# Three heads in one column tile of the values' matmuls, with zero-padded stationaries and one normalisation an image

**Profile.** One profiled execution on the slowest core, in us unless ns is written; L12 is line 12 of the kernel. 1 busy time (PEld: TensorE's weight loads), 2 busy tenths in 40 slices (PEclk: granted clock), 3 DMA queues, 4 the chain that ended last, 5 costly groups with the idle time before them and its releaser, 6 DMA issues.

```text
span 2473.9 us, 74238 instructions
## 1 busy us (share of the span) xinstructions
PE 2354.3 (95%) x24588; PEld 1640.1 (66%) x24588; DVE 1738.6 (70%) x6315; ACT 1438.0 (58%) x2650; POOL 1028.2 (42%) x1456
## 2 busy tenths in 40 slices
PE   5899999999999999999999999999999299999998
PEld 5566666666666666666666666666664188888887
DVE  1677777777777777777777777777775366666664
ACT  0577776777777677777776777777776022222221
POOL 3023343433333343333333433333432566666665
PEclk9899999999999999999999999999999599999999
DMA  4222222222222222222222222222210277676664
GB/s 121 58 56 64 67 76 71 64 65 65 64 64 76 72 63 66 65 64 70 69 73 63 66 65 63 65 71 76 64 46 16 85 205 220 212 216 216 217 213 136
DMA packets 165777, 232.95 MB, mean 94 GB/s; under 512 B 70497, under 2 KB 115486, under 8 KB 165489
## 3 DMA queue, kind: packets, MB, share of 16 engines
q1 hardware_dynamic: 131120, 173.11, 25.3%
q0 software_dynamic: 34368, 55.99, 6.6%
HBM read 171.65 MB, written 56.91 MB: 92 GB/s over the span
## 4 chain that ended last, share of the span: by engine, by line
PE 71%; issue 13%; POOL 11%; DVE 3%; ACT 0%; POOLq 0%; DMA 0%; DVEq 0%; ACTq 0%
PE job_bank L969 16%; PE pv_bank L1036 13%; PE pair_ps L1019 10%; PE pv_bank L1032 9%; POOL out L575 8%; PE job_bank L1060 6%; PE job_bank L1044 6%; PE job_bank L994 5%; PE pair_ps L1011 2%; POOL gate L573 1%; PE job_bank L982 1%; PE job_bank L1053 1%; DVE normed L725 1%; POOL sorted_rows L556 1%; PE pair_ps L943 0%
## 5 line engine op out<-in xcount | busy, mean ns | idle before, releaser
L608 ACT ACTIVATE probs<-pair_ps 128x546 f32<-128x546 f32 x1536 | 878.7, 624 | 414.5 <-PE pair_ps L1019 413.7
L556 POOL DMA_INDIRECT sorted_rows<-rows,place x384 | 404.0, 1052 | 104.9 <-issue 104.6
L969 PE MATMUL job_bank<-w_patch_sb,x_sb 128*128 128x196 f32 x2304 | 432.9, 338 | 8.4 <-DVE h L689 8.4
L1036 PE MATMUL pv_bank<-probs,v 128*9 128x273 f32 x6144 | 426.7, 394 | 0.0
L969 PEld LDWEIGHTS job_bank<-w_patch_sb,x_sb 128*128 128x128 f32 x2304 | 380.8, 192 | 38.3 <-issue 28.3
L629 ACT ACTIVATE hidden<-pair_ps,w_sb 96x256 f32<-96x256 f32 x280 | 116.5, 465 | 425.8 <-PE pair_ps L1120 425.8
L553 POOL TENSOR_TENSOR gate<-zero 1x1 f32<-1x1 f32 x128 | 31.7, 248 | 781.7 <-DVE place L826 776.8
L575 POOL DMA_INDIRECT out<-o_sb,in_sb x280 | 278.0, 993 | 111.0 <-issue 111.0
L1019 PE MATMUL pair_ps<-qb_T,qa_T 32*128 32x273 f16 x3072 | 314.4, 281 | 5.1 <-ACT probs L608 4.4
L1036 PEld LDWEIGHTS pv_bank<-probs,v 128*9 128x9 f32 x6144 | 172.5, 91 | 176.1 <-issue 2.2
L1120 PE MATMUL pair_ps<-turned,w_sb 96*96 96x256 f32 x1120 | 266.6, 381 | 0.0
(11 more groups left out here) (152 smaller groups left out, 3353.6 us busy)
## 6 DMA issues: line engine op xcount, KB each, us to landing
x_sb<-pieces SPq DMA_DIRECT2D x192, 384.0 KB, 3.2
w_sb<-experts SPq DMA_DIRECT2D x140, 336.9 KB, 3.4
in_sb<-sorted_rows SPq DMA_DIRECT2D x140, 200.0 KB, 2.6
v_rest<-v SPq DMA_DIRECT2D x512, 1.6 KB
txt_T_sb<-txt_T SPq DMA_DIRECT2D x64, 115.5 KB, 2.1
h<-txt SPq DMA_DIRECT2D x128, 48.0 KB
sorted_rows<-rows,place POOLq DMA_INDIRECT x384, 2.9
out<-o_sb,in_sb POOLq DMA_INDIRECT x280, 3.5
```

Of the source, the lines that this page charges most:

```text
L556: pool.indirect_dma_start(sorted_rows, bass.IndirectOffsetOnAxis(place[0:n, s, t:t + 1], 0), rows[0:n, s, t, :], None).then_inc(scattered[ ...
L608: act.activation(out_, src, ACT.Exp, scale=DK ** -0.5).then_inc(exp_done, 1)
L969: ins = pe.matmul(bank[:, at:at + E4], x_sb[:, q % X_SLOTS, k], w_patch_sb[:, k, :], start=k == 0, stop=k == KP - 1)
L1036: ins = pe.matmul(pv_bank[32 * g:32 * g + DK + 1, 0:T], v[:, img.slot, c, HG * j + g, :], probs[:, half, g, c, :], start=False, stop=c == 1)
```

**Timings so far.**

| what | before |
|---|---|
| median of 3 runs | 2475.65 us (2473.52 to 2475.98) |
| profiled execution | 2475.75 us, span 2473.9 us |
| PE busy | 2354.3 us (95%) |
| VectorE (DVE) busy | 1738.6 us (70%) |
| ScalarE (ACT) busy | 1438.0 us (58%) |
| GpSimd (POOL) busy | 1028.2 us (42%) |
| 300 to 1800 us: PE, DVE, ACT busy | 1486.44, 1142.62, 1073.70 of 1500 us |
| granted TensorE clock, 300 to 1800 us | 1.00 |

**Task.**

```python
h = concat(patches @ W.T + b + pos, txt)                 # (128, 273, 192)
xs = layernorm(h)[..., :96]
q = (cos(xs) * cos(theta)).reshape(B, S, 12, 8).transpose(0, 2, 1, 3)
probs = softmax(einsum('bhsd,bhtd->bhst', q, q) / sqrt(8))
attn = einsum('bhst,bhtd->bhsd', probs, q)               # back to (B, S, 96)
h = h + attn @ W_combine.T
h = h + ffn(layernorm(h))    # ffn: argmax expert of 4, gelu(x w1 + b1) w2 + b2, plus x
```

**Patch.** The values of one head now lie in windows of 32 columns that are zero but for the head's 8 columns and its ones. Head 4j + c (j from 0 to 2, c from 0 to 3) is multiplied through a window that starts 9j columns early, so that its result lands in columns 9j to 9j + 8 of column tile c, and zeros are added to the other heads of that tile. All twelve heads of an image so accumulate in one bank. The 17 remaining keys of the three heads of a column tile are stacked on 96 partitions and take one matmul a column tile. There is one copy to o_T, one set of three transposes and one normalisation an image; the two units s0 and s1 hold six small matmuls each, and both exponentials of them go over 96 partitions. The order of the columns q is permuted to fit (theta on the host, the normed values on VectorE), v lies in the space of w_sb, and all order lists are new.

```diff
@@ order lists
-PE_ORDER = ("s0:0 s1:0 qbT:1 norm0:-1 rank:-6 s2:0 s3:0 pv2:-1 s4:0 s5:0 norm1:-1 patch0:4 com1:-2 s6:0 s7:0 "
-            "patch1:4 qaT:1 zt:4 s8:0 s9:0 pv0:0 s10:0 s11:0 patch2:4 s12:0 s13:0 pv1:0 s0:1 s1:1 norm2:-1 qbT:2 "
-            "norm0:0 s2:1 s3:1 pv2:0 s4:1 s5:1 com0:-2 attnT:-1 norm1:0 s6:1 s7:1 pv0:1 s8:1 s9:1 qaT:2 com1:-1 "
-            "norm2:0 s10:1 s11:1 com0:-1 attnT:0 s12:1 s13:1 pv1:1").split()
+PE_ORDER = ("s0:0 s1:0 pv2:-1 s2:0 s3:0 qaT:1 qbT:1 patch0:4 s4:0 s5:0 norm:-1 patch1:4 s6:0 s7:0 attnT:-2 zt:4 "
+            "s8:0 s9:0 pv0:0 s10:0 s11:0 patch2:4 s12:0 s13:0 pv1:0 s0:1 s1:1 pv2:0 s2:1 s3:1 com0:-2 com1:-2 "
+            "s4:1 s5:1 qbT:2 qaT:2 attnT:-1 s6:1 s7:1 pv0:1 s8:1 s9:1 com1:-1 rank:-4 norm:0 s10:1 s11:1 pv1:1 "
+            "s12:1 s13:1 com0:-1").split()
-ACT_ORDER = ("s0:0 s1:0 s2:0 s3:0 s4:0 s5:0 cos:2 s6:0 s7:0 pv2:-1 s8:0 s9:0 s10:0 s11:0 pv0:0 s12:0 s13:0 s0:1 "
-            "s1:1 pv1:0 s2:1 s3:1 s4:1 s5:1 pv2:0 s6:1 s7:1 s8:1 s9:1 pv0:1 s10:1 s11:1 s12:1 s13:1 pv1:1").split()
+ACT_ORDER = ("s0:0 s1:0 copy:-1 s2:0 s3:0 cos:2 s4:0 s5:0 s6:0 s7:0 s8:0 s9:0 s10:0 s11:0 s12:0 s13:0 s0:1 s1:1 "
+            "s2:1 s3:1 copy:0 s4:1 s5:1 s6:1 s7:1 s8:1 s9:1 s10:1 s11:1 s12:1 s13:1").split()
...
@@ memory
-        v = sb("v", [128, SLOTS, NT, NH, DK + 1])
-        v_rest = sb("v_rest", [128, SLOTS, NG, 128])
+        v_rest = sb("v_rest", [128, SLOTS, HG, 32])
...
+        v = w_sb[:].rearrange("p s c -> p (s c)")[:, 0:SLOTS * NT * NH * 32].rearrange(
+            "p (s t h x) -> p s t h x", s=SLOTS, t=NT, h=NH)
...
@@ ScalarE: exponentials of s0 and s1, and the copy
-                        act.wait_ge(pv_done, img.n(NG, -NG))
-                    out_, src = ((probs_rest[:, img.two, 0:2], src[:, :, 0:T]) if u == 0 else
-                                 (probs_rest[:, img.two, 2], src[:, 0, 0:T]))
+                        act.wait_ge(pv_done, img.n(NG, 1 - 2 * NG))
+                    out_, src = probs_rest[0:32 * NG, img.two, 2 * u:2 * u + 2], src[0:32 * NG, :, 0:T]
...
-            def read_pv(img, j):
-                act.wait_ge(pv_done, img.n(NG, j + 1))
-                if img.back(1).exists or j >= 2:
-                    act.wait_ge(done["norm"], img.n(NG, j - 1))
-                act.copy(o_T[:, (img.base + j) % 2, 0:T], pv_bank[:, 0:T]).then_inc(pv_read, 1)
+            def read_pv(img):
+                act.wait_ge(pv_done, img.n(NG, NG))
+                if img.back(2).exists:
+                    act.wait_ge(done["norm"], img.n(1, -1))
+                act.copy(o_T[:, img.two, 0:T], pv_bank[:, 0:T]).then_inc(pv_read, 1)
...
@@ VectorE
-            def normalise(img, j):
-                dve.wait_ge(done["norm"], img.n(NG, j + 1))
-                src = job_banks[BANK[f"norm{j}", img.two]][:, 0:NT * 128].rearrange("p (t g x) -> p t g x", t=NT, g=HG)
-                link(dve.reciprocal(recip[:, j], src[:, :, :, DK].rearrange("p t g -> p (t g)")))
-                dst = attn[:, img.two, :, 32 * j:32 * j + 32].rearrange("p t (g d) -> p t g d", d=DK)
-                rv = recip[:, j].rearrange("p (t g) -> p t g", t=NT)[:, :, :, None].to_broadcast([128, NT, HG, DK])
-                dve.tensor_tensor(dst, src[:, :, :, 0:DK], rv, ALU.mult).then_inc(read["norm"], 1)
+            def normalise(img):
+                dve.wait_ge(done["norm"], img.n(1, 1))
+                src = job_banks[BANK["norm", img.two]][:, 0:NT * 128].rearrange("p (x c) -> p x c", c=32)
+                src = src[:, :, 0:NG * VW].rearrange("p x (j e) -> p x j e", e=VW)
+                link(dve.reciprocal(recip[:], src[:, :, :, DK]))
+                dve.tensor_tensor(attn[:, img.two].rearrange("p t (c j d) -> p (t c) j d", c=HG, d=DK), src[:, :, :, 0:DK],
+                                  recip[:, :, :, None].to_broadcast([128, NT * HG, NG, DK]), ALU.mult).then_inc(read["norm"], 1)
...
@@ TensorE: scores of the 17 remaining keys
-                    for x, j in enumerate((0, 1) if u == 0 else (2,)):
-                        for g in range(HG):
-                            at = slice(32 * g, 32 * g + 32)
-                            ins = pe.matmul(dst[at, x, 0:T], qa_T[at, two, j, 256:TK], qb_T[at, two, j, 0:T],
+                    for x in range(2):
+                        at = slice(64 * u + 32 * x, 64 * u + 32 * x + 32)
+                        for j in range(NG):
+                            ins = pe.matmul(dst[32 * j:32 * j + 32, x, 0:T], qa_T[at, two, j, 256:TK], qb_T[at, two, j, 0:T],
                                             start=True, stop=True)
...
@@ TensorE: values
-                if img.back(1).exists or j > 0:
-                    pe.wait_ge(pv_read, img.n(NG, j))
...
-                for g in range(HG):
-                    at = slice(32 * g, 32 * g + 32)
-                    pe.matmul(pv_bank[at, 0:T], v_rest[:, img.slot, j, at], probs_rest[:, img.two, j, :],
-                              start=True, stop=False)
-                for c in range(2):
-                    for g in range(HG):
-                        ins = pe.matmul(pv_bank[32 * g:32 * g + DK + 1, 0:T], v[:, img.slot, c, HG * j + g, :],
-                                        probs[:, half, g, c, :], start=False, stop=c == 1)
+                if j == 0:
+                    if img.back(1).exists:
+                        pe.wait_ge(pv_read, img.n(1))
+                    pe.wait_ge(v_moved[img.slot], img.in_slot(16 * NG, 16 * NG))
+                    for c in range(HG):
+                        pe.matmul(pv_bank[32 * c:32 * c + 32, 0:T], v_rest[0:32 * NG, img.slot, c, :],
+                                  probs_rest[0:32 * NG, img.two, c, :], start=True, stop=False)
+                for t in range(2):
+                    values = v[:, img.slot, t].rearrange("p h x -> p (h x)")
+                    for c in range(HG):
+                        at = 32 * (HG * j + c) - VW * j
+                        ins = pe.matmul(pv_bank[32 * c:32 * c + 32, 0:T], values[:, at:at + 32], probs[:, half, c, t, :],
+                                        start=False, stop=j == NG - 1 and t == 1)
                 ins.then_inc(pv_done, 1)
...
-            def norm(img, p, j):
-                bank = take_bank(f"norm{j}", img, p)
-                pe.wait_ge(pv_read, img.n(NG, j + 1))
+            def norm(img, p):
+                bank = take_bank("norm", img, p)
+                pe.wait_ge(pv_read, img.n(1, 1))
                 for t in range(NT):
                     ins = pe.transpose(bank[:, 128 * t:128 * t + 128],
-                                       o_T[:, (img.base + j) % 2, 128 * t:128 * t + 128], ident[:])
+                                       o_T[:, img.two, 128 * t:128 * t + 128], ident[:])
                 ins.then_inc(done["norm"], 1)
```

More of the change, by code:

```diff
@@ L32 @@
 NG, HG = 3, 4
+VW = DK + 1
 TURNED = (128, 128, 66)
@@ new lines @@
+ACT_ORDER = ("s0:0 s1:0 copy:-1 s2:0 s3:0 cos:2 s4:0 s5:0 s6:0 s7:0 s8:0 s9:0 s10:0 s11:0 s12:0 s13:0 s0:1 s1:1 "
+            "s2:1 s3:1 copy:0 s4:1 s5:1 s6:1 s7:1 s8:1 s9:1 s10:1 s11:1 s12:1 s13:1").split()
+DVE_ORDER = ("angle:3 ln2:-3 qaT:1 norm:-1 qbT:1 qv:2 qb:2 embedA:4 qa:2 qv:3 qb:3 attnT:-2 ln1:4 embedB:4 ln1:5 "
+            "choose:-4 com0:-2 com1:-2 qbT:2 attnT:-1 qaT:2 qa:3 ln2:-2 com1:-1 rank:-4 norm:0 angle:4 com0:-1").split()
+POOL_ORDER = ("rstd2:-4 rstd1:4 scatter:-4 scatter:-3").split()
@@ L75 @@
+SP_ORDER = ("vrest:0 loadA:4 tscore:0 texts:4 vrest:1 loadB:4").split()
 JOBS = ("patchA", "patchB", "norm", "attnT", "qaT", "qbT", "com0", "com1", "rank")
 JOB_OF = {"patch0": "patchA", "patch2": "patchB"}
-NO_JOB = ("patch1", "zt", "pv", "s")
 def parse(entry):
@@ L292, in early_fusion_kernel @@
         probs = sb("probs", [128, 2, HG, 2, T])
-        probs_rest = sb("probs_rest", [128, 2, NG, T])
+        probs_rest = sb("probs_rest", [128, 2, HG, T])
         o_T = sb("o_T", [128, 2, 128 * NT])
-        recip = sb("recip", [128, NG, NT * HG])
+        recip = sb("recip", [128, NT * HG, NG])
         attn = sb("attn", [128, 2, NT, NQ])
@@ L322, in early_fusion_kernel @@
         in_sb = sb("in_sb", [128, SLOTS_B, TJ, ROW])
-        w_sb = sb("w_sb", [WP, SLOTS_B, WC])
+        w_sb = sb("w_sb", [128, SLOTS_B, WC])
         x2_sb = sb("x2_sb", [128, 2, TJ, D])
@@ L427, in move_values @@
                 sp.wait_ge(v_ready, img.n(1, 1))
-                for g in range(HG):
-                    sp.dma_start(v_rest[32 * g:32 * g + REST, s, :, 32 * g:32 * g + DK],
-                                 v[0:REST, s, 2, g::HG, 0:DK]).then_inc(v_moved[s], 16)
+                for j in range(NG):
+                    at = 32 * j
+                    sp.dma_start(v_rest[at:at + REST, s, :, VW * j:VW * j + DK],
+                                 v[0:REST, s, 2, HG * j:HG * j + HG, 0:DK]).then_inc(v_moved[s], 16)
             def move_scores(img):
@@ L456, in fetch @@
                     "(p j) r -> p j r", j=TJ)).then_inc(rows_in[k], 16)
```

(42 more changed lines are left out.)

**Estimate beforehand.** TensorE was taken to bound the first stage: 2476 - 225 for removed work + 19 for small scores + 13 for new waits = 2283 us, less about 5 for a shorter lag, so 2278 us, range 2235 to 2325 us.

**After the run.** Run time went down by 6.5%.

The changed kernel takes 2314.27 us (2313.81 to 2317.26, 4 runs) against 2475.61 us in the runs beside it: a ratio of 0.9352, with an interval of 0.9338 to 0.9366, 161 us less.

The account below looks back on a forecast made before the run.

Parts of the forecast that it names:

- TensorE sets the pace: First stage: TensorE is busy 1486 of 1500 us at the full clock, 28.85 us a pair, so its losses are gained.
- removed work: Two of three sets on the 17 remaining keys and of transposes go: 1.76 us an image, 225 us for 128 images.
- The wider windows: Values' matmuls with windows of 32 columns instead of 9 on TensorE should cost nothing.
- The small scores: Twelve matmuls an image run at most three abreast, not four: an estimated third more, 0.15 us an image, 19 us.
- New waits of TensorE for exponentials: Pv without its first set fills only about 1.04 us against two exponentials' 1.25 us: 0.1 us an image, 13 us.
- Drain and start: The kernel's drain and start should move by a few us only.
- the shorter lag of the last steps: At the end of the stage, the last steps' shorter lag may give back about 5 us, from 2283 to 2278.
- the average pair for every pair: First stage: 28.85 us a pair was averaged over 52 pairs, and the saving of 1.76 us applied to all 128 images.
- The strongest way to end slower: Exposed cosines with two table loads and small scores in a row: 29.7 us a pair, 2530 us; chance of slower 0.03.

**Why the prediction was right, and where it was not.**

The forecast was 2278 us with a range of 2235 to 2325; the kernel took 2314.27 us, a gain of 161 us where 198 were forecast.

- TensorE sets the pace, so its removed work is gained one for one: right. With the removed sets issued again (three sets on the 17 remaining keys and nine transposes an image) and every copy and normalisation still saved, the kernel took 2519 us, and a common pair of images 28.61 us, against 28.46 before and 25.46 with the change. The removed matmuls and transposes are the main cause of the gain: 1.92 + 1.57 = 3.49 us a pair by the two traces, 3.52 in the forecast.
- The wider windows cost nothing: right within 0.08 us a pair. Sixteen instructions with 32 columns take 1.04 us, as those with 9 did.
- The small scores take a third more, as only three matmuls go abreast (0.3 us a pair): wrong. They take 0.84 us a pair (0.91 with the loops written out), 0.92 before. The row of four abreast was not evidence for what three would take.
- New waits of TensorE for exponentials, 0.2 us a pair: right in kind and size. The scores s2 to s13 take 0.26 us a pair more. The patch and combine matmuls take 0.30 us more, which was in no term; why was not tried. By luck the sum of a common pair came out exact: 3.02 us forecast, 3.00 measured.
- Drain and start move by a few us, and the shorter lag of the last steps gives back about 5: right in size, wrong in sign. With the loops written out in both kernels the change gains 187 us, and the common pairs alone make 64 x 3.00 = 192, so the two ends cost 5 us. That is 10 of the 36 us between 2278 and 2314.
- The step that failed is the one that took the average pair for every pair, and so put at nothing what the change does to the jumps back of the engines' loops, one every four pairs. They took back 26 us, the rest of the 36. The 12 long pairs cost 19 us before and 45 us after. With all loops of the first stage written out and nothing else changed, the changed kernel took 2268.64 us, 45.6 us less, and the kernel before 2455.27 us, 18 to 20 us less. At the jump VectorE stands twice, 2.3 to 2.7 and 1.7 to 2.1 us, and ScalarE once, 1.8 to 2.3 us, where before only VectorE stood, once, for 2.7 to 3.0 us. TensorE's transposes of o_T need a bank that VectorE reads only after its two stands, and so they start 8.9 to 9.2 us into the long pair instead of 5.3. ScalarE's stand and a granted clock of 0.50, in nine of the 12 long pairs, lie in the same time and make them no longer. With VectorE's loop alone written out ScalarE's stand and the fall of the clock still cost 34 us (2302.79 us in all); with ScalarE's alone written out the clock fell only after the wait for VectorE, and the kernel was slower, 2335.21 us. The trace of before showed the signs: 13.6 us of idleness of TensorE in 1500 us, in stretches one loop turn apart.
- The strongest way to end slower, with the cosines and their table loads exposed and the small scores in a row, did not come about: in a common pair the cosines hold up nobody, and without jumps TensorE was busy for 1349 of 1350 us.

What stays open is why VectorE stands twice at its jump now and ScalarE once, where VectorE stood once before and ScalarE not at all. In the traces VectorE's loop turn went from 579 to 507 instructions and ScalarE's from 338 to 298, and the steps around the jump are others; which of this matters was not tried.

**What to carry to other kernels.**

Price a removed step by the distance from its start to the next start on the engine that sets the pace, not by its summed busy time: the two groups lost 2.0 x 2/3 + 1.57 x 2/3 = 2.4 us of summed busy time an image (208.2 and 162.7 us for 104 images in the trace before), while from start to start they lost 1.75 us, and the whole common pair gained 1.5 us an image. Then list the lengths of the single periods, not only their mean: a period that is long at every turn of the loop has a cause and a price of its own, and it needs slack in the new order just where the jump falls. Removing one of two stands can make things worse, as writing out ScalarE's loop alone did (2335 us against 2314), so take both or look at who waits next. And a slow clock costs only what no other wait covers: look for the same stretch at the full clock before giving it a price.

**What the runs showed of the hardware.**

At the jump back of its loop VectorE stood 2.7 to 3.0 us in the kernel before (579 instructions recorded a turn) and 2.3 to 2.7 us in the changed one (507), where it stood a second time soon after, for 1.7 to 2.1 us; the profile shows nothing that it waited for. ScalarE stood 1.8 to 2.3 us in the changed kernel (298 instructions) and not at all in the kernel before (338). All stands are gone when the loops are written out, and the straight code shows none like them. The Trainium skill, in "Runtime: NRT & Kernel Launch", section "Instruction fetch mechanics", says that a taken branch to a place outside the window that the engine holds must first fetch the target. These traces agree in that straight code has no such stands, and jumps have them, 1.8 to 3.0 us long; but ScalarE's jump in the kernel before had none, and no trace shows which targets lay outside the window. The DMA queues do not settle it. From 300 to 1650 us the one of the two instruction queues with the smaller packets moved 138 packets (1.13 MB) in the changed kernel and 74 (0.61 MB) with its loops written out, but in the kernel before it moved 73 with the loops and 72 without, though VectorE stood at each jump there too.

A short idleness of TensorE can cost more than itself. With VectorE's loop written out TensorE was idle for 1.2 to 1.8 us in each long pair; in seven of them the granted clock then fell to 0.50 and the pair took 28.6 to 30.6 us, in five it did not, after 1.2 to 1.5 us, and the pair took 27.0 to 27.3 us. With ScalarE's loop written out the idle stretch was 3.2 to 3.6 us, the clock fell in 11 of 12 long pairs, and a patch step took 4.13 us instead of 2.15. After 0.84 us, in the kernel before, it stayed at 1.00 all 12 times. In the changed kernel itself the fall cost nothing that shows, because TensorE had to wait for VectorE in any case.
